# Sigmoid attention: reciprocal deviations split into three bf16 parts and spread over the head rows by a bf16 matmul of 24 rows instead of an fp32 one of 8

**Profile.** How to read it: one execution, slowest core, us unless ns; L and a number is a source line. 1 busy time by engine, 2 the same in 40 slices (tenths; PEclk the granted TensorE clock), 3 DMA queues, 4 the chain that set the end, 5 groups by cost and what they waited for, 6 DMA issues and landing times. The chain is left out here.

```text
span 1772.7 us, 23504 instructions
## 1 busy us (share of the span) xinstructions
PE 1482.8 (84%) x6927; PEld 694.9 (39%) x6927; DVE 892.7 (50%) x2141; ACT 799.5 (45%) x1450; POOL 485.3 (27%) x465
## 2 busy tenths in 40 slices
PE   4999998989999948998698988988992059999992
PEld 1233332323333224554133333333331048877772
DVE  3877777676777624333244324324416832233274
ACT  1465555455565622223586757757670021112250
POOL 3213213031222004240223113112201035556464
PEclk8799999889999979999799999989996579999996
DMA  8626244261543012120676347337435013445542
GB/s 140 135 46 83 52 63 68 36 80 31 73 62 42 12 25 90 48 86 12 84 84 92 45 79 107 48 59 95 69 50 170 6 30 104 110 118 156 147 141 81
DMA packets 130826, 135.47 MB, mean 76 GB/s; under 512 B 20574, under 2 KB 118246, under 8 KB 130726
## 3 DMA queue, kind: packets, MB, share of 16 engines
q1 hardware_dynamic: 121798, 120.33, 37.7%
q0 software_dynamic: 7920, 13.12, 3.5%
q10 hardware_dynamic: 1008, 0.92, 0.2%
HBM read 54.61 MB, written 24.64 MB: 45 GB/s over the span
## 5 line engine op out<-in xcount | busy, mean ns | idle before, releaser
L448 DVE TENSOR_REDUCE a_neg_max<-a_max 128x1 f32<-128x512 f32 x512 | 325.2, 681 | 98.1 <-PE a_max L598 90.4
L303 ACT ACTIVATE a_probs<-a_score 128x512 f32<-128x512 f32 x512 | 280.8, 598 | 201.5 <-PE a_score L619 195.8
L1308 ACT ACTIVATE c_probs<-c_score 128x512 f32<-128x512 f32 x512 | 269.5, 618 | 93.9 <-PE c_score L1586 74.4
L598 PE MATMUL a_max<-a_k_stack,a_q_stack 97*128 97x512 bf16 x512 | 208.1, 409 | 32.6 <-DVE a_neg_max L448 17.7
L619 PE MATMUL a_score<-a_q_stack,a_k_stack 100*128 100x512 bf16 x512 | 201.8, 397 | 19.2 <-DMA a_q_stack<-a_neg_rows 13.2
L1586 PE MATMUL c_score<-c_q_stack,c_k_stack 96*128 96x512 bf16 x512 | 156.8, 390 | 28.4 <-issue 15.8
L2414 PE MATMUL e_ps_y<-d_w,e_hT 128*128 128x256 f32 x640 | 142.8, 385 | 11.1 <-DVE e_y L2307 10.2
L633 PE MATMUL a_pv<-a_probs,a_v_ones 128*32 128x512 f32 x1024 | 143.5, 634 | 0.4 <-ACT a_sums L284 0.4
L2399 PE MATMUL e_ps_h<-e_xT,d_w 128*128 128x320 f32 x512 | 140.8, 436 | 0.5 <-ACT e_xT L2187 0.5
L1600 PE MATMUL c_pv<-c_probs,c_v_pad 128*32 128x512 f32 x1024 | 139.2, 617 | 0.0
L2194 ACT ACTIVATE e_hT<-e_ps_h,d_b 128x640 f32<-128x640 f32 x64 | 50.7, 793 | 191.0 <-PE e_ps_h L2399 191.0
(11 more groups left out here) (335 smaller groups left out, 2042.9 us busy)
## 6 DMA issues: line engine op xcount, KB each, us to landing
d_w<-mw SPq DMA_DIRECT2D x16, 1024.0 KB, 7.5
a_k_stack<-a_parts SPq DMA_DIRECT2D x96, 128.0 KB, 4.3
a_q_stack<-a_parts SPq DMA_DIRECT2D x96, 128.0 KB, 6.3
c_k_stack<-c_parts SPq DMA_DIRECT2D x96, 128.0 KB, 5.7
c_q_stack<-c_parts SPq DMA_DIRECT2D x96, 128.0 KB, 7.8
b_w<-fw SPq DMA_DIRECT2D x16, 512.0 KB, 3.8
a_ctxT<-ctxT SPq DMA_DIRECT2D x8, 512.0 KB, 3.6
a_values<-a_sums SPq DMA_DIRECT2D x128, 32.0 KB, 2.0
```

Source lines behind the costliest of these rows:

```text
L303: nc.scalar.activation(probs[:, kc, hh, :], ps_score[hh % 2][:], ACT.Exp, scale=SCALE).then_inc(probs_ready, 1)
L448: nc.vector.tensor_reduce(neg_max[:, (v // HG) % 2, s, v % HG:v % HG + 1], ps_max[(4 * v + s) % MX_RING][:], AX.X, ALU.max, negate=True).t ...
L598: nc.tensor.matmul(ps_max[(4 * v + s) % MX_RING][:], q_stack[par][0:K_MAX, v, s * P:(s + 1) * P], k_stack[par][0:K_MAX, v, :], start=True, ...
L1308: nc.scalar.activation(probs[:, kc, hh, :], ps_score[hh][:], ACT.Sigmoid, scale=SCALE).then_inc(probs_ready, 1)
```

**Old kernel.**

| what | value |
|---|---|
| time, median of 3 runs | 1769.74 us (1763.75 to 1773.0) |
| the profiled execution: time, span | 1774.73 us, 1772.7 us |
| TensorE busy | 1482.8 us, 84% |
| VectorE busy | 892.7 us, 50% |
| ScalarE busy | 799.5 us, 45% |
| sigmoid attention, 900 to 1276 us of the span | TensorE 341.32 busy of 376.00, VectorE 142.16, ScalarE 258.44 |
| one conversion of 128x512 fp32 to bf16 on VectorE there (L1412) | 427 ns mean |
| one sqrt of 128x512 on ScalarE there (L1279) | 687 ns median |

**Reference program.**

```python
def _layernorm(x, gamma, beta):
    mu = jnp.mean(x, axis=-1, keepdims=True)
    var = jnp.var(x, axis=-1, keepdims=True)
    return (x - mu) * jax.lax.rsqrt(var + EPS) * gamma + beta
...
qh = _layernorm(qh, gq, bq) * scale
kh = _layernorm(kh, gk, bk)
attn = jax.nn.sigmoid(jnp.einsum('bhqd,bhkd->bhqk', qh, kh))
x = jnp.einsum('bhqk,bhkd->bhqd', attn, vh)
```

**Patch.** The reciprocals (8 heads, each tile's rows repeated through its 32-row group) are split on VectorE: rows 0 to 7 of a group keep the value rounded to bf16, rows 8 to 15 what is left rounded to bf16, rows 16 to 23 the rest. That takes four VectorE instructions a batch (`split_std`). The spread is then one bf16 matmul of 24 rows, and the rows' sum in the matmul puts the value together again. The variances move from unit 7 to unit 6, the reciprocal thereby to unit 7, and the split stands at unit 8; the wait of the reciprocal for the spreads of the batch before is dropped.

```diff
+            if i == 0:
+                nc.vector.tensor_scalar(self.part_of_row, as_int[:, 0:1], 3 * HC, None, ALU.bitwise_and
+                                        ).then_inc(self.row_parts, 1)
+                dve.wait_ge(self.row_parts, 1)
+                for at_least, factor in ((1, self.not_first), (2, self.is_third)):
+                    nc.vector.tensor_scalar(factor, self.part_of_row, float(at_least * HC), -1.0, ALU.is_ge, ALU.mult
+                                            ).then_inc(self.row_parts, 1)
...
-            nc.vector.tensor_scalar(m32, as_int, 0.0, value, ALU.is_equal, ALU.mult).then_inc(self.means, 1)
+            nc.vector.tensor_scalar(m32 if i == 0 else self.spread_bf, as_int, 0.0, value, ALU.is_equal, ALU.mult
+                                    ).then_inc(self.means, 1)
...
+        rstd_high, rstd_next = (square[:, 0, n * S // 2:(n + 1) * S // 2].bitcast(BF16) for n in range(2))
+        rstd_parts = square[:, 3, 0:S // 2].bitcast(BF16)
...
-        AT = {KEYS0: 0, KEYS1: 1, XT0: 2, XT1: 3, QUERIES0: 4, QUERIES1: 5, VARIANCES: 7, V0: 8, V1: 13}
+        AT = {KEYS0: 0, KEYS1: 1, XT0: 2, XT1: 3, QUERIES0: 4, QUERIES1: 5, VARIANCES: 6, V0: 8, V1: 13}
...
             def invert_std(bb):
                 dve.wait_ge(a_empty, bb * A_ITEMS + (VARIANCES + 1))
-                if not (isinstance(bb, int) and bb == 0):
-                    spread_before = len(D_FIRST) if isinstance(bb, int) and bb == 1 else d_before(bb - 1)
-                    dve.wait_ge(d_ready, spread_before)
-                nc.vector.reciprocal(head_rstd[:], head_std[:]).then_inc(head_rstd_ready, 1)
+                nc.vector.reciprocal(head_rstd[:], head_std[:]).then_inc(inverted, 1)
+
+            def split_std(bb):
+
+                dve.wait_ge(inverted, bb * 4 + 1)
+                nc.vector.tensor_copy(rstd_high, head_rstd[:]).then_inc(inverted, 1)
+                dve.wait_ge(inverted, bb * 4 + 2)
+                nc.vector.scalar_tensor_tensor(head_std[:], rstd_high, not_first, head_rstd[:], ALU.mult, ALU.add
+                                               ).then_inc(inverted, 1)
+                dve.wait_ge(inverted, bb * 4 + 3)
+                nc.vector.tensor_copy(rstd_next, head_std[:]).then_inc(inverted, 1)
+                dve.wait_ge(inverted, bb * 4 + 4)
+                nc.vector.scalar_tensor_tensor(rstd_parts, rstd_next, is_third, head_std[:], ALU.mult, ALU.add
+                                               ).then_inc(head_rstd_ready, 1)
...
             invert_std(0)
+            split_std(0)
...
                     if not last and u == AT[VARIANCES] + 1:
                         invert_std(b + 1)
+                    if not last and u == AT[VARIANCES] + 2:
+                        split_std(b + 1)
...
-                nc.tensor.matmul(spread_bank(bb, k)[:], spread[32 * k:32 * k + HC].rearrange("p a h -> p (a h)"),
-                                 head_rstd[32 * k:32 * k + HC, :], start=True, stop=True,
+                rows = slice(32 * k, 32 * k + 3 * HC)
+                nc.tensor.matmul(spread_bank(bb, k)[:], spread[rows], rstd_parts[rows], start=True, stop=True,
                                  tile_position=(32 * k, 0)).then_inc(d_ready, 1)
```

More of the change, by code:

```diff
@@ L1061, in __init__ @@
         self.as_int = sb("as_int", [P, 2, P], I32)
+        self.spread_bf = self.as_int[:, 0, 64:128].bitcast(BF16)
+        self.part_of_row = self.as_int[:, 0, 32:33]
+        self.not_first, self.is_third = (self.as_int[:, 0, n:n + 1].bitcast(F32) for n in (33, 34))
         self.ctxT = [sb(f"ctxT{i}", [P, KC, S]) for i in range(2)]
@@ L1069, in __init__ @@
                                                                 sem("centred"))
+        self.row_parts = sem("row_parts")
     def fetch(self, sp, io):
@@ L1143, in sigmoid_attention @@
         gq, bq, gk, bk, eps = operands.gq, operands.bq, operands.gk, operands.bk, operands.eps
-        average, spread, ctxT, v_pad = operands.average, operands.spread, operands.ctxT, operands.v_pad
+        average, spread, ctxT, v_pad = operands.average, operands.spread_bf, operands.ctxT, operands.v_pad
+        not_first, is_third = operands.not_first, operands.is_third
         ctx_in, router_in = operands.ctx_in, operands.router_in
@@ L1167, in sigmoid_attention @@
         squared, head_rstd_ready, scaled = sem("squared"), sem("head_rstd_ready"), sem("scaled")
+        inverted = sem("inverted")
         part0, rest_ready, part1, part2 = sem("part0"), sem("rest_ready"), sem("part1"), sem("part2")
```

**Effect.** The kernel now needs 1.3% more time.

The changed kernel took 1796.05 us (median of 4 runs, 1794.17 to 1803.04) beside 1771.37 us of the kernel before (4 runs by now, 1763.75 to 1785.53): a ratio of 1.0127, with an interval of 1.0079 to 1.0175 (the plain quotient of the two medians, 1.0139, lies inside it). It is slower, by about 1.3%.

A forecast was written before the change was run, and what follows sets the result against it. TensorE bounds the sigmoid attention as a whole, but VectorE's chain the units with spreads. A later first scaling (6 us) and the first batch's split (1.4) sum to +7.5 us, 6 taken: 1776 us, range 1763 to 1785.

The forecast's parts named there:

- a shorter spread gains little: Sigmoid attention's spreads: TensorE gives up about 0.8 us each, some 25 us over 32, little of it on the path.
- the wait: Behind ScalarE's table loads and square root, with the variances at unit 6: TensorE runs out of scores for about 2 us.
- 0.9 us later in each of seven batches, 6 us: First scaling of a batch in the sigmoid attention: starts near 1007.1 us, before at 1006.17.
- the chain: From first scaling to second transpose: scaling, conversions, GpSimd's remainders, stacking DMAs; a shorter spread only lengthens TensorE's waits.
- seven equal batches: Sigmoid attention: the first scaling starts 0.9 us later in each of seven batches, 6 us.
- The split ahead of the first batch: Ahead of the first batch: the split's 2.2 us less a spread's 0.8 add 1.4 us.
- The rival of the forecast: Sigmoid attention: TensorE's work sets units; 0.8 us of 28 spreads less 2 us of seven batches; faster by over 0.5%: 0.17.

**Why the forecast had the cause right and the size wrong.**

The forecast was 1776 us, 6 more than before, in a range of 1763 to 1785; measured were 1796.05, a ratio of 1.0127 (1.0079 to 1.0175).

**Main cause.** The variances were moved one unit ahead, but the projection of values that used to stand right behind them was not. Under ScalarE's table load, square root and table load back (3.25 us) TensorE had nothing to do: it waited 2.08 to 2.10 us in each of the seven batches, and behind six of these waits it then ran at 1.2 GHz (granted clock 0.53 over 3.4 us in one batch, where eight value matmuls took 1.94 us instead of 1.06). With the projection of values moved along by one unit, and nothing else, the changed kernel took a ratio of 1.0009 (0.9977 to 1.0041): the loss is gone. With the move alone made in the kernel before, the ratio was 1.0087 (1.0059 to 1.0116).

**Right: a shorter spread gains little.** TensorE gave up 0.74 us a spread (1.12 to 0.384), some 24 us over 32, and the forecast said that nearly all of it would turn into waits, since VectorE's chain of scaling the projections and splitting them sets the pace from the first scaling of a batch on. The wait before the fourth spread grew from 0.59 to 1.65 us. With the short spread alone (variances where they were, one conversion instead of the split) the ratio was 0.9945 (0.9912 to 0.9977): about 10 of the 24 us.

**Right: the wait.** "About 2 us" were forecast behind the table loads, 2.08 measured. The Trainium skill (ScalarE: Activation LUTs, What ACT_TABLE_LOAD costs) states about 1283 ns for a table load, and the trace agrees with 1.28 us. It adds a drain of about 1380 ns to every switch; no such time shows here, the square root starts 0.02 us after its load.

**Wrong: what the wait costs.** The step that failed is the term by which the first scaling of a batch would start "0.9 us later in each of seven batches, 6 us". It priced the work behind the wait at full speed. The distance from the second projection of queries to the first scaling in the same batch, worked out from starts in the timelines, shows what is missing:

| kernel | from, to (us) | distance | against before | ratio |
|---|---|---|---|---|
| before | 991.71, 1006.17 | 14.46 | | |
| changed | 994.93, 1011.82 | 16.89 | +2.43 | 1.0127 |
| changed, filler under the table loads | 992.43, 1007.89 | 15.46 | +1.00 | 1.0062 |
| changed, values moved along | 985.88, 1001.16 | 15.28 | +0.82 | 1.0009 |
| changed, move undone | 993.01, 1008.43 | 15.42 | +0.96 | 1.0076 |
| only the move | 992.03, 1009.87 | 17.84 | +3.38 | 1.0087 |
| only the short spread | 997.81, 1011.53 | 13.72 | -0.74 | 0.9945 |

With TensorE kept busy by useless matmuls the first scaling came 1.00 us late, close to the forecast 0.9; without them 2.43. The 1.43 between is the clock. The delay goes through to the second transposes of finished rows unchanged (distance 34.54 before, 36.95 after: +2.41), as the forecast said of the chain. This distance is not the whole time, as the ratios beside it show: kernels with nearly the same delay differ by what the clock did later in the batch.

**Wrong: seven equal batches.** In the first of them, which prepares the second batch, the clock did not fall behind the wait (1.00 from 885.30 to 888.70 us):

```profile
885.30 0.79 PE L1615 MATMUL c_score<-c_q_stack,c_k_stack 96*128 96x512 bf16 x2 [2.10 <-ACT c_probs L1324]
886.02 1.06 PE L1629 MATMUL c_pv<-c_probs,c_v_pad 128*32 128x512 f32 x8
```

Here the first scaling came 1.00 us late (14.39 us behind the second projection of queries before, 15.39 after): the price of the wait without the clock, in the changed kernel itself. In the six others, where the clock fell, it came 3.84 us late once and 2.23 to 2.51 us late five times. That is 16.7 us in seven batches, beside the forecast 6. The split ahead of the first batch cost 1.7 us (square root's end to first scores, 22.34 and 24.01; forecast 1.4), but it lies before the stage of 28.0 us, which is counted from the first scores.

**Most of the rest is the clock again.** In two batches TensorE stayed slow for over 10 us behind the wait before the second transposes, which is as long as it was before (2.16 and 2.15 us). The windows are of 10 us behind that wait, after and before:

```profile
1104.00:1114.00 10.00, 10.00 (x42) 4.82 (x40) 2.77 (x12) 3.26 (x6) 2.93 (x6) 0.50 1.18 125
```
```profile
1095.00:1105.00 10.00, 10.00 (x61) 4.47 (x60) 4.85 (x17) 6.56 (x13) 3.99 (x6) 1.00 1.18 126
```

From these transposes to the scores behind the next projection of keys the same work took 14.06 us after and 7.85 us before:

```profile
1103.58 1.11 PE L1647 MATMUL c_dve<-ident,c_xn 128*128 128x128 f32 x4 [2.16 <-DVE c_xT L1480]
...
1117.64 0.60 PE L1615 MATMUL c_score<-c_q_stack,c_k_stack 96*128 96x512 bf16 x2
```
```profile
1094.65 0.66 PE L1618 MATMUL c_dve<-ident,c_xn 128*128 128x128 f32 x4 [2.15 <-DVE c_xT L1454]
...
1102.50 0.60 PE L1586 MATMUL c_score<-c_q_stack,c_k_stack 96*128 96x512 bf16 x2
```

That is 6.2 us, and as much in the other batch, 12.4 together. With the 16.7 us this makes 29.1; all the rest of the stage is about 1 us shorter than before, which leaves the 28.0. Why the same wait makes the clock fall in one place and not in another was not tested and stays open. Its length alone does not decide: in the kernel before, the clock fell behind this wait in two batches (2.13 and 1.94 us) and not behind that of 2.15. The Trainium skill (TensorE: Matmul & The Clock Gate, What's actually happening) has a gate that sets one of two clocks by how busy TensorE has been; 1.94 beside 1.06 us for the same matmuls agrees with two levels.

**The rival of the forecast** (the chain gives way and the shorter spreads come back, near 1761 us) did not come about in the changed kernel. With the short spread alone the time fell by about as much, but the chain did not give way: the first scaling came 0.74 us earlier, and the second transposes as far behind it as before (20.11 and 20.08 us).

**The split is not free either.** With the move undone, TensorE waited 1.64 us for the split before the first spread, the first scaling came 0.96 us late, and the ratio was 1.0076 (1.0045 to 1.0108). The move does what it should for the split, done 1.7 us before it is needed; it only took the filler from where that was needed.

**What came back with the values moved along.** The first scaling is still 0.82 us late in six batches, and TensorE waits 0.94 us for the split, and yet the time is that of before within its interval. In the profiles the stage is 2.6 us longer than before. Some 2.8 us came back in the two batches in which the clock of the kernel before had fallen behind the second transposes (5.90 and 6.00 us from there to the logits, 4.45 in the same batches here). The 2.6 us left are too few to show in the times, whose interval is 0.32%, some 5.7 us, to either side.

**What to carry to other kernels.**

When an item of a software pipeline is moved, look at what its neighbour was filling: the work that covers another engine's long step (here two table loads) has to move with it. A short wait of TensorE is to be priced with the matmuls behind it, read from a trace where the clock fell, not by its length alone; and only where the next step waits for TensorE. Where a chain on another engine sets the pace, slow matmuls cost nothing up to that chain's end (20.06 us beside 20.08 here), and a shorter matmul is mostly a longer wait.

**What the runs showed of the hardware.**

- Behind waits of 1.64 and 2.08 us, with TensorE busy before and after, the granted clock fell to 1.2 GHz (0.50 in a window behind the first, 0.53 behind the second). It did not always follow: behind a wait of 2.10 us it stayed at 1.00 in the first batch of the changed kernel, and a wait of 1.66 us before the fourth spread was followed by value matmuls of 1.07 us with the values moved along, and one of 1.65 us by matmuls of 1.94 us in the changed kernel.
- TensorE work whose results nobody reads can pay: seven bf16 matmuls (1.67 us) in a wait of 2.08 us brought the ratio from 1.0127 to 1.0062.
- A `scalar_tensor_tensor` of 128x512 took 0.75 us on VectorE with a bf16 or an fp32 output, more than the 0.68 us of the scaling (a product of fp32 tiles, one of them in PSUM); the four instructions of the split took 2.45 us from the first's start to the last's end.
